# First query product and its key product in two halves, the second behind the first score tiles

### Which function is being tuned?

```python
qn = layernorm(x, ln_q_g, ln_q_b)              # x: 100 x 256
q = qn @ Wq * 64 ** -0.5                       # 16 heads of 64
k, v = jnp.split(media @ Wkv, 2, axis=-1)      # media: 1444 x 128
sim = jnp.einsum('bhid,bhjd->bhij', q, k)
sim = jnp.where(media_mask[:, None, None, :], sim, neg_inf)
out = jnp.einsum('bhij,bhjd->bhid', jax.nn.softmax(sim, axis=-1), v)
x = x + jnp.tanh(attn_gate) * (out @ Wo)
```

### What does the change do?

The loads of `wq` and `wk0` are cut into halves of eight heads; the second halves come behind `ctxT` and the mask, with a semaphore of their own. TensorE does the first half of both products, then the score tiles of unit 0, the second half of the query product, the tiles of unit 1, and the second half of the key product. The evictions and splits of ScalarE and VectorE follow that order. GpSimd makes the mask bias in three pieces. The identity's load is counted with the media rows, and one semaphore (`k_one`) is merged into another.

```diff
--- before.py
+++ after.py
@@ -212,7 +212,7 @@
 
 
         load = {n: sem(f"load_{n}") for n in [
-            "x", "consts", "pos", "ctxT", "wq", "wk0", "mask", "ctx", "wv0", "wo", "w12", "qkv", "rot", "d1", "l1att", "kst0", "kst1", "kst2", "kst3",
+            "x", "consts", "pos", "ctxT", "wq", "wk0", "q_late", "mask", "ctx", "wv0", "wo", "w12", "qkv", "rot", "d1", "l1att", "kst0", "kst1", "kst2", "kst3",
             "mem", "gate", "gu", "down"]}
         consts = sem("consts")
         mean_mm, centred, squared, var_mm = sem("mean_mm"), sem("centred"), sem("squared"), sem("var_mm")
@@ -231,7 +231,7 @@
         A0 = {n: sem(f"a0_{n}") for n in ATT}
         A1 = {n: sem(f"a1_{n}") for n in ["q_z", "q_p", "s_mm", "smax", "nmax", "neg_t", "st_mm", "p_exp", "pv_mm",
                                           "pv_cp", "u_ok", "den_mm", "o_ev", "made"]}
-        k_mm, k_hi, k_fin, k_one, cv_mm, cv_ok = (sem(n) for n in ("k_mm", "k_hi", "k_fin", "k_one", "cv_mm", "cv_ok"))
+        k_mm, k_hi, k_fin, cv_mm, cv_ok = (sem(n) for n in ("k_mm", "k_hi", "k_fin", "cv_mm", "cv_ok"))
 
         rope, kbd_ok, kbd_p, sa_s, sa_x, sa_den, sa_e, sa_t, sa_pt, sa_pv, sa_rec, sa_rb = (
             sem(n) for n in ("rope", "kbd_ok", "kbd_p", "sa_s", "sa_x", "sa_den", "sa_e", "sa_t", "sa_pt", "sa_pv",
@@ -304,11 +304,14 @@
 
             ld(x[:, :, :], ins["xT"], "x")
             ld(vec[:, :], ins["vec"], "consts")
-            ld(wq, ins["wq"], "wq")
-            ld(wk0, ins["wk0"], "wk0")
+            half = M0 * P // 2
+            ld(wq[:, :, 0:half], ins["wq"][:, :, 0:half], "wq")
+            ld(wk0[:, 0:M0 // 2, :], ins["wk0"][:, 0:M0 // 2, :], "wk0")
             ld(rawT[:, :], ins["ctxT"], "ctxT")
             ld(mask_u8, ins["mask"].partition_broadcast(P), "mask")
-            ld(ident[:, :], ins["ident"], "mask")
+            ld(wq[:, :, half:], ins["wq"][:, :, half:], "q_late")
+            ld(wk0[:, M0 // 2:M0, :], ins["wk0"][:, M0 // 2:M0, :], "q_late")
+            ld(ident[:, :], ins["ident"], "ctx")
             ld(rawn[:, 0:FULL, :], ins["ctx"][0:FULL * P, :].rearrange("(c p) d -> p c d", p=P), "ctx")
             ld(rawn[0:TAIL, FULL:CHUNKS, :], ins["ctx"][FULL * P:SK, :].rearrange("(c p) d -> p c d", p=TAIL), "ctx")
             ld(postab, ins["postab"], "pos")
@@ -346,7 +349,7 @@
                     row, of = HQ * g + n * CHD1, HQ * g + r * CHD1
                     ld(kst[row:row + CHD1, r, :].bitcast(FP32), part[of:of + CHD1, :].bitcast(FP32), f"kst{r}")
 
-            sp.wait_ge(k_one, 1)
+            sp.wait_ge(A1["made"], 2)
             sp.wait_ge(k_hi, NP)
             stack(0, 0, khi)
             stack(0, 2, khi)
@@ -432,23 +435,27 @@
             start_clock(EARLY[1])
             var(0)
             start_clock(EARLY[2])
+            def q0_half(half):
+                for m in range(4 * half, 4 * half + 4):
+                    last = dense(ps[:, 2 + half, (m % 4) * S:(m % 4 + 1) * S],
+                                 [(wq[:, c, m * P:(m + 1) * P], xn[:, c, :]) for c in range(C)])
+                last.then_inc(mm["q0"], 1)
+
+            def q0_keys(half):
+                pe.wait_ge(ev["q0"], half + 1)
+                pe.wait_ge(q0_odd, half + 1)
+                for xq in range(2 * half, 2 * half + 2):
+                    for i in range(2):
+                        m = 2 * xq + i
+                        last = pe.matmul(ps[:, 4 + xq, 2 * i * S:2 * (i + 1) * S], wk0[:, m, :], qbd[:, m, :, :],
+                                         start=True, stop=True)
+                    last.then_inc(A0["q_mm"], 1)
+
             pe.wait_ge(norm_ok, 2)
             pe.wait_ge(load["wq"], 16)
-            for m in range(M0):
-                last = dense(ps[:, 2 + m // 4, (m % 4) * S:(m % 4 + 1) * S],
-                             [(wq[:, c, m * P:(m + 1) * P], xn[:, c, :]) for c in range(C)])
-                if m % 4 == 3:
-                    last.then_inc(mm["q0"], 1)
+            q0_half(0)
             pe.wait_ge(load["wk0"], 16)
-            for xq in range(QP):
-                if xq % 2 == 0:
-                    pe.wait_ge(ev["q0"], xq // 2 + 1)
-                    pe.wait_ge(q0_odd, xq // 2 + 1)
-                for i in range(2):
-                    m = 2 * xq + i
-                    last = pe.matmul(ps[:, 4 + xq, 2 * i * S:2 * (i + 1) * S], wk0[:, m, :], qbd[:, m, :, :],
-                                     start=True, stop=True)
-                last.then_inc(A0["q_mm"], 1)
+            q0_keys(0)
 
             a = A0
 
@@ -512,8 +519,13 @@
             for u in range(len(UNITS0[0])):
                 for j in range(NP):
                     s0_piece(0, u, j)
-
-            pe.wait_ge(load["mask"], 32)
+                if u == 0:
+                    pe.wait_ge(load["q_late"], 32)
+                    q0_half(1)
+                if u == 1:
+                    q0_keys(1)
+
+            pe.wait_ge(load["ctx"], 48)
             for k in range(len(UNITS0)):
                 items = plan0(k)
                 for _, it in (i for i in items if i[0] < 0):
@@ -898,11 +910,13 @@
             norm(0, ACT.Exp, centre=True)
             a = A0
             act.wait_ge(consts, 3)
-            for half in range(2):
+
+            def q0_even(half):
                 act.wait_ge(mm["q0"], half + 1)
                 act.activation(qbd[0:DH0, 4 * half:4 * half + 4, 0, :],
                                ps[0:DH0, 2 + half, 0:4 * S].rearrange("p (m t) -> p m t", m=4), ACT.Copy, scale=DH0 ** -0.5)\
                    .then_inc(ev["q0"], 1)
+
             def t0_hi(j):
                 k0, k1 = PIECES[j]
                 act.activation(thi[:, k0:k1], rawT[:, k0:k1], ACT.Copy).then_inc(a["t_hi"], 1)
@@ -911,13 +925,14 @@
                 act.wait_ge(a["q_mm"], xq + 1)
                 act.activation(qhi[:, 4 * S * xq:4 * S * (xq + 1)], ps[:, 4 + xq, 0:4 * S], ACT.Copy).then_inc(a["q_hi"], 1)
 
+            q0_even(0)
             act.wait_ge(load["ctxT"], 16)
             t0_hi(0)
             q0_hi(0)
             t0_hi(1)
             t0_hi(2)
-            for xq in range(1, QP):
-                q0_hi(xq)
+            q0_hi(1)
+            q0_even(1)
 
 
             def p0_exp(g, u):
@@ -945,6 +960,9 @@
 
             for u in range(len(UNITS0[0])):
                 p0_exp(0, u)
+                if u == 0:
+                    q0_hi(2)
+                    q0_hi(3)
             for k in range(len(UNITS0)):
                 items = plan0(k)
                 for s in range(CHUNKS + 2):
@@ -1136,7 +1154,8 @@
             norm(0, "ln_q_g", "ln_q_b", src=xc)
 
             dve.wait_ge(consts, 3)
-            for half in range(2):
+
+            def q0_odds(half):
                 dve.wait_ge(mm["q0"], half + 1)
                 dve.tensor_scalar(qbd[DH0:P, 4 * half:4 * half + 4, 1, :],
                                   ps[DH0:P, 2 + half, 0:4 * S].rearrange("p (m t) -> p m t", m=4), DH0 ** -0.5, None, ALU.mult)\
@@ -1154,6 +1173,7 @@
                 dve.tensor_tensor(qlo[:, c0:c1], ps[:, 4 + xq, 0:4 * S], qhi[:, c0:c1].bitcast(FP32), ALU.subtract)\
                    .then_inc(a["q_lo"], 1)
 
+            q0_odds(0)
             t0_lo(0)
             q0_lo(0)
             t0_lo(1)
@@ -1164,8 +1184,8 @@
 
                 n, s, m = NP * unit_index(g, u) + j, slot0(g, u), UNITS0[g][u]
                 k0, k1 = PIECES[j]
-                if n == 0:
-                    dve.wait_ge(a["bias"], 1)
+                if n < NP:
+                    dve.wait_ge(a["bias"], n + 1)
                 if j == 0 and u == 0 and g >= 1:
                     wait(dve, a["t_mm"], (g - 1) * CHUNKS)
                 if j == 0 and u == 2 and g == 1:
@@ -1206,6 +1226,8 @@
                     s0_neg(0, u, j)
                 if u < QP - 1:
                     q0_lo(u + 1)
+                if u == 0:
+                    q0_odds(1)
             for k in range(len(UNITS0)):
                 items = plan0(k)
                 for _, it in (i for i in items if i[0] < 0):
@@ -1305,7 +1327,7 @@
                 dve.tensor_reduce(best, scores, AX.X, ALU.max).then_inc(b["smax"], 1)
                 if (n + 1) % (QUADS * NP) == 0:
                     if r == 0:
-                        dve.wait_ge(b["made"], 2)
+                        dve.wait_ge(b["made"], 3)
                     dve.wait_ge(b["smax"], n + 1)
                     dve.tensor_reduce(negs[:, r, MAX_ROW:P:HQ], negmin3[0:S, QUADS * (r % 2):QUADS * (r % 2 + 1), :], AX.X, ALU.max, negate=True)\
                        .then_inc(b["nmax"], 1)
@@ -1426,9 +1448,10 @@
             pool.memset(qbd, 0.0).then_inc(consts, 1)
             pool.wait_ge(consts, 3)
             a = A0
-            pool.wait_ge(load["mask"], 32)
-            pool.tensor_scalar(bias[:, :], mask_u8, BIG, -BIG, ALU.mult, ALU.add).then_inc(a["bias"], 1)
-            pool.wait_ge(load["ctx"], 32)
+            pool.wait_ge(load["mask"], 16)
+            for k0, k1 in PIECES:
```

(4 more changed lines are left out.)

### What does the profiler show before the change?

One profiled execution on the slowest core, in us unless ns is written; L12 is line 12 of the kernel. 1 busy time (PEld: TensorE's weight loads), 2 busy tenths in 40 slices (PEclk: granted clock), 3 DMA queues, 4 the chain that ended last, 5 costly groups with the idle time before them and its releaser, 6 DMA issues.

```text
span 239.5 us, 4393 instructions; the slowest of 8 cores (238.0 to 239.5 us)
## 1 busy us (share of the span) xinstructions
PE 222.8 (93%) x1714; PEld 178.6 (75%) x1714; DVE 138.8 (58%) x342; ACT 120.3 (50%) x247; POOL 37.5 (16%) x58
## 2 busy tenths in 40 slices
PE   7799899999999999889999989998999799999991
PEld 6787688789888879779976775465666599858580
DVE  0379886487587573240448459999960436053534
ACT  3365675755555664346336430365677532136563
POOL 3028730011020040740012019000000000000000
PEclk9999999999999999999999999999999999999999
DMA  5983999700000000224343439900000000000000
GB/s 106 295 189 102 372 340 317 251 1 0 3 0 0 0 3 0 66 40 70 64 72 63 71 104 321 280 5 0 3 3 3 3 3 0 0 0 3 0 0 17
DMA packets 9239, 18.96 MB, mean 79 GB/s; under 512 B 1946, under 2 KB 6402, under 8 KB 8706
## 3 DMA queue, kind: packets, MB, share of 16 engines
q1 hardware_dynamic: 9218, 18.68, 28.2%
HBM read 16.35 MB, written 0.10 MB: 69 GB/s over the span
## 4 chain that ended last, share of the span: by engine, by line
PE 71%; DVE 19%; DMA 3%; ACT 3%; issue 2%; SPq 0%; DVEq 0%; ACTq 0%
PE ps L398 12%; PE ps L489 11%; PE ps L475 7%; PE ps L466 7%; PE ps L684 5%; PE ps L698 5%; DVE negmin L1305 4%; PE ps L667 3%; DMA early<-in_wq 3%; DVE wide L1174 3%; PE ps L421 3%; PE ps L817 2%; PE ps L761 2%; PE ps L553 2%; PE ps L388 2%
## 5 line engine op out<-in xcount | busy, mean ns | idle before, releaser
L933 ACT ACTIVATE pt<-ps 128x384 fp32r<-128x384 f32 (+5 forms) x48 | 24.0, 501 | 25.9 <-PE ps L475 25.4
L489 PE MATMUL ps<-pt,split 128*128 128x384 f32 (+5 forms) x144 | 36.0, 363 | 0.2 <-DVE pt L1195 0.2
L1195 DVE TENSOR_TENSOR pt<-ps,pt 128x384 fp32r<-128x384 f32 (+5 forms) x48 | 27.3, 570 | 12.3 <-ACT pt L933 12.0
L1022 ACT ACTIVATE wide<-ps 128x400 f32<-128x400 f32 (+1 forms) x48 | 22.2, 502 | 21.9 <-PE ps L684 21.1
L466 PE MATMUL ps<-split,qr 128*128 128x512 f32 (+3 forms) x117 | 32.2, 400 | 1.0 <-DVE negmin L1174 0.4
L1305 DVE TENSOR_REDUCE negmin<-ps 100x1 f32<-100x512 f32 (+1 forms) x48 | 28.2, 652 | 1.0 <-PE ps L667 0.8
L1174 DVE CUSTOM_DVE_ANT_0 wide<-ps,bias 128x512 f32<-128x512 f32 (+3 forms) x39 | 24.6, 653 | 6.4 <-PE ps L466 6.4
L489 PEld LDWEIGHTS ps<-pt,split 128*128 128x128 f32 (+1 forms) x144 | 23.9, 189 | 4.0 <-DVE pt L1195 1.8
L475 PE MATMUL ps<-ident,wide 128*128 128x128 f32 (+1 forms) x156 | 25.0, 273 | 0.7 <-ACT wide L926 0.7
L475 PEld LDWEIGHTS ps<-ident,wide 128*128 128x128 f32 (+1 forms) x156 | 19.3, 137 | 5.3 <-issue 1.4
L466 PEld LDWEIGHTS ps<-split,qr 128*128 128x128 f32 (+1 forms) x117 | 19.7, 185 | 4.7 <-issue 1.5
(11 more groups left out here) (204 smaller groups left out, 330.3 us busy)
## 6 DMA issues: line engine op xcount, KB each, us to landing
early<-in_gu SPq DMA_DIRECT2D x4, 688.0 KB, 8.6
early<-in_w SPq DMA_DIRECT2D x2, 1024.0 KB, 13.4
wqkv<-in_qkv SPq DMA_DIRECT2D x2, 768.0 KB, 15.8
split<-bias SPq DMA_DIRECT2D x32, 45.1 KB
early<-in_down SPq DMA_DIRECT2D x2, 640.0 KB, 11.7
early<-in_wq SPq DMA_DIRECT2D x1, 1024.0 KB, 8.1
early<-in_wo SPq DMA_DIRECT2D x1, 1024.0 KB, 11.0
wgate<-in_wgate SPq DMA_DIRECT2D x2, 512.0 KB, 11.2
```

The source lines that it names most:

```text
L489: last = pe.matmul(ps[:, 6, 0:w], lh[0:kr, c, :], rh[0:kr, tt % RING, 0:w], start=c == 0 and i == 0, stop=c == CHUNKS - 1 and i == 2)
L933: act.activation(pthi[0:kr, tt % RING, 0:w], ps[0:kr, 3 + tt % RING, 0:w], ACT.Copy).then_inc(a["pt_hi"], 1)
L1195: dve.tensor_tensor(ptlo[0:kr, tt % RING, 0:w], ps[0:kr, 3 + tt % RING, 0:w], pthi[0:kr, tt % RING, 0:w].bitcast(FP32), ALU.subtract).then ...
```

### How fast was the old version?

| | |
|---|---|
| median of 3 | 242.47 us (241.88, 258.51, 242.47) |
| profiled execution, its own time | 241.29 us |
| its span, slowest core | 239.5 us (cores 238.0 to 239.5) |
| granted TensorE clock, by core | 0.992 to 0.999 |
| TensorE busy | 222.8 us, 93% |
| VectorE / ScalarE / GpSimd busy | 138.8 / 120.3 / 37.5 us |
| chain that ended last | TensorE 71%, VectorE 19%, DMA 3%, ScalarE 3% |
| bytes loaded by the first five DMAs | x 100, vec 14.5, wq 1024, wk0 512, ctxT 722 KB |

### What was expected?

Bound first by a load, then by TensorE and VectorE together. First score at about 13.0 instead of 16.06 us, 3.35 us given back, last exponential at 28.0 against 28.71: 0.7 us off, 241.7 us predicted, between 240.5 and 242.9.

### What happened to the run time?

Slower: a run takes 0.63% more time than it did.

The changed kernel takes 244.20 us in the median of 11 runs (242.14 to 245.27), the kernel before 242.47 us. The ratio is 1.0063, 95% interval 1.0035 to 1.0092: slower by about 1.5 us, where 241.7 us, 0.8 us faster, had been forecast. The profiled execution took 244.25 us. Some runs of a kernel fall into a slower state of a whole die; they are left out of every ratio here.

The account below looks back on a forecast made before the run.

Parts of the forecast that it names:

- The product starts 1.3 us earlier: Start of the kernel: with half the bytes the first query-weight load is there by 8.52 us, so the product starts 1.3 us earlier.
- The first score starts at about 13.0: After half of both products, an eviction, and one chunk's rounding and residue, the first score starts at about 13.0, was 16.06 us.
- 3.35 us are given back: Second halves of both products (3.79 and 2.90 us, halved) now stand between score units on TensorE, giving back 3.35 us.
- The late halves land before 15.3 us: Loads of the weights' second halves should land before 15.3 us, just as TensorE asks for them.
- The strongest way to the other side: Late halves land late, TensorE waits about 1.5 us, ScalarE's late eviction shifts all exponentials; kernel takes 243.5 us.

### Why was the prediction wrong?

The main cause of the slowdown: the second halves of the two products used to run while the first score's operands were still being loaded and split, which cost nothing; behind the first scores they lie on the path, and the first score did not move forward enough to pay for it. In the mean of the eight profiled cores the first score came 0.71 us earlier (15.22 to 14.51), and the stretch from there to the first transpose grew by 2.08 us (12.78 to 14.86). On a core that waited for no load and kept its full clock it still took 14.25 us, where the cores of before took 12.5 to 13.1. Behind the first transpose each core takes 210.8 us in both kernels. The new order alone, with the loads of before, took 244.66 us (ratio 1.0111), the cores' mean span going from 239.3 to 241.4 us; with the second half of the query product put back in front of the key product it took 242.94 us (1.0045), mean span 240.0.

The 1.37 us by which the two profiles differ in the mean look like the whole of the measured 1.5 us, and that is chance. The time goes by the slowest core. Over many executions the mean span of the cores grew by 0.6 us and that of the slowest core by 1.4; the rest is wider spread between the cores. The waits for the media rows and for the late halves, and falls of the granted clock, each struck some cores and not others; how the spread divides among them stays open.

- **"The product starts 1.3 us earlier": wrong, though the load did land earlier.** The product started 0.17 us earlier in the mean. The first half of the query weight landed at 7.6 us in the mean (5.9 to 8.8), the whole weight at 8.7 before; but the product also needs the normalised input, ready at 7.8 to 8.4 us, and stands behind the kernel's own warm-up matmuls. On four of eight cores these ended last, and the product started at 8.51 to 9.45 us with its load and input already there. Moreover the 1.31 us of waiting for the query weight was read from the page's core, the slowest of eight; on the other seven the product started at 8.16 to 9.68 us, mean 8.8; the wait was 0.88, 0.60, 0.56 and 0.26 us on four of them and not seen on three, 0.45 in the mean of all eight. A wait of the slowest core was taken for that of the kernel.
- **"The first score starts at about 13.0": the step that failed most.** It started at 14.5 in the mean and 15.7 on the slowest core. Of the 1.5 us in the mean, 0.2 are the product's later start (8.7 instead of 8.5). Another 0.4 are the path from the product to the first score, which was counted as 4.5 us and takes 4.9 on a core that waits for no load. The remaining 0.9 are the term that was missing: a wait for the media rows, which are issued behind the weights. ScalarE stood up to 2.07 us for them, and on the seven cores where it did, the first score came 2.0 to 2.4 us after they landed. Before the change they had landed at 12.9 us in the mean, just ahead of ScalarE's first rounding at 13.2, so there was little idle time to win; after it they landed at 12.2, 0.7 us earlier, and the first score came 0.71 us earlier. With their first 512 columns loaded ahead of the weights that wait was gone on every core, but the weight landed later, so the first score came only 0.14 us earlier and the time was 242.54 us (ratio 1.0023, an interval that overlaps with that of the change). Fewer bytes ahead did not bring the media rows forward in proportion: 768 KB less was issued in front of them. By 13.26 us the slowest core had moved 193 GB/s x 13.26 us = 2.56 MB, while the loads up to and with the media rows are 1.64 MB, so later loads had moved in part before it was complete. By the Trainium skill (DMA: Bandwidth & Descriptors, "Queues, rings and completion order") completion is not first in, first out for one issuing engine, since a later descriptor may finish its write before an earlier one. The 0.9 MB moved too early agree with that, and so does the late half of the query weight on the same core: issued behind the media rows and the mask, it landed at 13.3 us, with the former and before the latter (13.7).
- **"3.35 us are given back": about right, and misjudged in what it is set against.** From first score to first transpose 15.0 us were forecast and 14.9 measured, of which some is waits and a clock fall on single cores; a core without either took 14.25. What was missed is that the 3.35 us had cost nothing in their old place. With the second half of the query product put back there the first score started no later (15.46 against 15.75 us), and the stage was 1.27 us shorter.
- **"The late halves land before 15.3 us": wrong, and mostly hidden.** They had landed at 15.9 us in the mean, and on two of eight cores by 15.3. Because the first score was late itself, only two cores still waited for them, 1.21 us on one (until 17.03) and 0.26 us on the other. Both had their media rows early, so the two loads cap the gain from both sides.
- **The mask bias in pieces** had been given no cost. On three cores where a piece began just ahead of VectorE's first residue, that residue took 1.08 to 1.11 us instead of 0.69, and stood in the chain to the first score. Before, the bias in one piece had run beside the second residue, which took 1.27 to 1.80 us on seven cores; so the pieces moved a cost ahead of the first score that had stood behind it. By the Trainium skill (SBUF — State Buffer, "SBUF: two separate sides") a VectorE operation with two SBUF inputs and a GpSimd operation that reads SBUF exclude each other on a shared port pair, the one that starts first going first; the 0.4 us agree in kind. It was not isolated by a run.
- **The strongest way to the other side** had been given as late halves, 1.5 us of waiting and 243.5 us. The number was near by luck, as those waits were a small part of the loss. The range ended at 242.9 us, below the 244.2 measured.

On one core the granted clock also fell (0.66 and 0.77 between 16 and 22 us), behind 2.65 us of idle TensorE, and its first transpose came 2.4 us behind the others' latest. It explains the span of that profile and 0.34 of its 1.37 us in the mean. As the cause of the slower median it was not borne out: with five matmuls added in the gap no core's clock fell in the profile, and the kernel took 243.33 us beside 243.06 us for the changed kernel on the same chip. How much the falls add over many executions stays open: in the first series of the changed kernel six of eleven had a core with a span of 242.4 us or more, and these six have the higher median, 244.4 against 242.4 us.

### What carries over to other kernels?

Before work is moved, look at what its engine would do in the place it leaves: in front of a load-bound wait a product of 1.9 us cost nothing here, between the score tiles it cost 1.3 us. Ask also what else the first instruction behind a load waits for, once the load comes earlier: here it was the next load and the kernel's own warm-up matmuls. Read a wait at the start of a kernel on all cores, as the page shows the slowest one: its 1.31 us were about 0.45 us in the mean.

### What did the hardware show that was not expected?

- Half the bytes landed sooner, but not by half. The whole query weight (1024 KB) landed 6.3 to 8.1 us after its issue on the eight cores, 7.1 in the mean; its first half alone (512 KB) 4.2 to 7.2 us after, 5.9 in the mean. The late half, as large but issued behind the media rows and the mask, took 9.3 to 11.8 us.
- The media load's first use lay between 11.45 us on one core and 13.29 us on another in one execution of the same program, and the slowest of the eight cores is what counts.
- The granted clock fell on 5 of the 24 cores of the three profiles with the longest gaps (the changed kernel twice, and its order with the loads of before), and on none of 40 in the others. The five had idled 2.15 to 2.65 us ahead of the first score; two that had idled 2.21 and 2.31 us kept the full clock. A first unit then took 3.26 to 3.79 us instead of 2.2 to 2.7. One stretch shows exactly 0.50, which is 1.2 GHz; the Trainium skill (TensorE: Matmul & The Clock Gate, "Part 1: The HAM clock gate") names 1.2 and 2.4 GHz as the only two levels, and by that the 0.66 and 0.77 of other stretches are mixtures of both.
